# Routed attention kernel on one core: a written-out order of calls for each engine, in place of sixteen steps of one head each

### What does this kernel compute?

```python
xn = _layernorm(x)
q, k, v = ...                                   # 16, 4, 4 heads of 64
logits = (xn @ wr).reshape(B, N, H, K_NODES).transpose(0, 2, 1, 3)
tk_vals, tk_idx = jax.lax.top_k(logits, TOP_K)  # 2 of 4 nodes
tk_w = jax.nn.softmax(tk_vals, axis=-1)
m_i = member.astype(jnp.int32)
pos = jnp.cumsum(m_i, axis=2) - m_i
for n in range(K_NODES):
    c, s = cos_c[pos[..., n]], sin_c[pos[..., n]]
    qr = q * c + _rotate_half(q) * s
    kr = k * c + _rotate_half(k) * s
    scores = jnp.einsum('bhid,bhjd->bhij', qr, kr) * SCALE
    scores = jnp.where(causal[None, None] & member[..., n][:, :, None, :], scores, NEG)
    outs.append(jnp.einsum('bhij,bhjd->bhid', jax.nn.softmax(scores, axis=-1), v))
y = (tk_w[..., None] * jnp.take_along_axis(jnp.stack(outs, axis=3), tk_idx[..., None], axis=3)).sum(axis=3)
attn = y.transpose(0, 2, 1, 3).reshape(B, N, H * D) @ wo
s = jnp.einsum('btd,dm->btm', xn, Win) + bin_
g = jnp.einsum('btmh,mh->btm', jax.nn.relu(s[..., None] * W1 + b1), W2) + b2
out = x + attn + jnp.einsum('btm,md->btd', g, Wout) + bout
```

### Which lines change?

The calls themselves, their tiles and their shapes stay, and so does the number of each. What changes is the order in which each engine makes them. The step loop with its lags and step numbers is gone: each engine has one list for a whole sequence, and the lists cross the boundary between sequences at different heads (PE begins a sequence with `mix_values` of pair 4 and the last score part of the sequence before, DVE with `invert1` of its head 13, POOL with `scale` of its head 12). What runs over at the end of the last sequence stands in `finish`. Three calls take the count that they wait for as an argument, as it no longer follows from the step: `transpose_probs` (pairs whose output has left `p_pt`), `mix_values` (heads whose transposed weights are kept) and `project_out` (whose wait for `v_made` or `out_read` moved from the step loop into the call). The output's store and the reload of `x_out` on SP became two functions, with the same waits.

```diff
             def steps(b, par, more, more2):
...
+                if more2:
+                    load_ln(b + 2, par)
+                place(b, 3, par)
+                replicate(b, 3, par)
+                replicate(b, 4, par)
+                place(b, 2, par)
+                replicate(b, 5, par)
+                place(b, 4, par)
+                replicate(b, 6, par)
+                place(b, 5, par)
+                replicate(b, 7, par)
+                if more:
+                    place(b + 1, 0, 1 - par)
+                    replicate(b + 1, 0, 1 - par)
+                place(b, 7, par)
+                place(b, 6, par)
+                if more:
+                    place(b + 1, 1, 1 - par)
+                    replicate(b + 1, 1, 1 - par)
+                    replicate(b + 1, 2, 1 - par)
+                if not first(b):
+                    store(b - 1, 1 - par)
+                if more:
+                    load_out(b + 1, 1 - par)
 
...
 
-            def transpose_probs(b, g):
+            def transpose_probs(b, g, mixed):
                 G = b * NH + g
                 pe.wait_ge(probs_made, G + 1)
                 wait(pe, pt_made, G)
...
 
-            def mix_values(b, hp, par):
+            def mix_values(b, hp, par, turned):
 
                 H, vs = b * HP + hp, slice(D * (hp // 2), D * (hp // 2) + D)
-                pe.wait_ge(pt_made, 2 * H + 2)
+                pe.wait_ge(pt_made, b * NH + turned)
...
 
-            def project_out(b, par, part):
+            def project_out(b, par, part, more):
 
                 if part == 0:
+                    if more:
+                        pe.wait_ge(v_made, b + 3)
+                    else:
+                        pe.wait_ge(out_read, b)
                     pe.wait_ge(relu_made, HC * b + HC)
...
+            def steps(b, par, more, more2):
+                if not first(b):
+                    mix_values(b - 1, 4, 1 - par, 10)
+                    scores(b - 1, 7, 2)
+                    transpose_probs(b - 1, 10, 5)
+                scores(b, 0, 0)
+                if not first(b):
+                    transpose_probs(b - 1, 11, 5)
+                    mix_values(b - 1, 5, 1 - par, 12)
+                project_q(b, 2, par)
+                if not first(b):
+                    transpose_probs(b - 1, 12, 6)
+                scores(b, 0, 1)
+                if not first(b):
+                    transpose_probs(b - 1, 13, 6)
+                    mix_values(b - 1, 6, 1 - par, 14)
+                scores(b, 0, 2)
+                if more:
                     positions(b + 1, 1 - par)
-                if more and k == 2:
+                scores(b, 1, 0)
+                if not first(b):
+                    transpose_probs(b - 1, 14, 7)
+                project_q(b, 3, par)
+                scores(b, 1, 1)
+                scores(b, 1, 2)
+                if not first(b):
+                    transpose_probs(b - 1, 15, 7)
+                project_k(b, 2, par)
+                if more:
                     codes(b + 1, 1 - par)
-                if more and k == 3:
+                scores(b, 2, 0)
+                if not first(b):
+                    mix_values(b - 1, 7, 1 - par, 16)
+                if more:
                     transpose_positions(b + 1)
-                if more and TURN_STEP <= k < TURN_STEP + NG:
-                    turn(b + 1, k - TURN_STEP)
-                if more and k == TURN_STEP + NG:
+                scores(b, 2, 1)
+                project_q(b, 4, par)
+                if more:
+                    turn(b + 1, 0)
+                transpose_probs(b, 0, 0)
+                scores(b, 2, 2)
+                project_q(b, 5, par)
+                transpose_probs(b, 1, 0)
+                scores(b, 3, 0)
+                if more:
...
+                if more:
+                    turn(b + 1, 3)
+                project_k(b, 3, par)
+                mix_values(b, 1, par, 4)
+                scores(b, 4, 0)
+                scores(b, 4, 1)
+                if more:
                     values(b + 1, 1 - par)
-                if OUT_STEP <= k < OUT_STEP + 3 and not first(b):
-                    if k == OUT_STEP:
-                        if more:
-                            pe.wait_ge(v_made, b + 2)
-                        else:
-                            pe.wait_ge(out_read, b - 1)
-                    project_out(b - 1, 1 - par, k - OUT_STEP)
-                if k == OUT_STEP + 3 and not first(b):
+                project_q(b, 6, par)
+                transpose_probs(b, 4, 2)
+                scores(b, 4, 2)
+                transpose_probs(b, 5, 2)
+                if not first(b):
+                    project_out(b - 1, 1 - par, 0, more)
+                mix_values(b, 2, par, 6)
+                project_q(b, 7, par)
+                transpose_probs(b, 6, 3)
+                scores(b, 5, 0)
+                scores(b, 5, 1)
+                if not first(b):
+                    project_out(b - 1, 1 - par, 1, more)
+                transpose_probs(b, 7, 3)
+                scores(b, 5, 2)
+                if more:
+                    project_k(b + 1, 0, 1 - par)
+                if not first(b):
+                    project_out(b - 1, 1 - par, 2, more)
+                mix_values(b, 3, par, 8)
+                if more:
+                    project_q(b + 1, 0, 1 - par)
+                scores(b, 6, 0)
+                if not first(b):
                     transpose_out(b - 1)
...
+            def steps(b, par, more, more2):
+                keep_later(b, 0, 0)
+                if not first(b):
+                    keep_probsT(b - 1, 12)
+                keep_later(b, 0, 1)
+                if not first(b):
+                    keep_probsT(b - 1, 13)
+                    exps(b - 1, 14, 1)
+                    exps(b - 1, 15, 0)
+                    keep_yT(b - 1, 6, 1 - par)
+                keep_later(b, 0, 2)
+                if not first(b):
+                    exps(b - 1, 15, 1)
+                keep_later(b, 1, 0)
+                if not first(b):
+                    keep_probsT(b - 1, 14)
+                exps(b, 0, 0)
+                exps(b, 1, 0)
+                keep_later(b, 1, 1)
+                exps(b, 0, 1)
...
+                keep_later(b, 4, 0)
+                keep_later(b, 4, 1)
+                keep_yT(b, 1, par)
+                exps(b, 6, 0)
+                if more:
+                    keep_values(b + 1, 1 - par)
+                keep_probsT(b, 4)
+                exps(b, 6, 1)
+                keep_probsT(b, 5)
+                keep_later(b, 4, 2)
+                if more:
+                    absolutes(b + 1, 1 - par, 2)
+                    absolutes(b + 1, 1 - par, 3)
+                exps(b, 7, 1)
+                keep_yT(b, 2, par)
+                exps(b, 7, 0)
+                exps(b, 8, 0)
+                keep_probsT(b, 6)
+                keep_later(b, 5, 0)
+                if more:
+                    trig(b + 1, 1 - par)
+                keep_later(b, 5, 1)
+                exps(b, 8, 1)
+                keep_later(b, 5, 2)
+                exps(b, 9, 0)
+                keep_probsT(b, 7)
+                if more:
+                    keep_k(b + 1, 0)
...
+                relu(b, par, 0)
+                relu(b, par, 1)
...
+                relu(b, par, 3)
+                relu(b, par, 4)
+                relu(b, par, 5)
+                relu(b, par, 6)
+                relu(b, par, 7)
+                keep_later(b, 7, 1)
...
+            def steps(b, par, more, more2):
+                if more:
+                    route(b + 1, 1 - par, 3)
+                if not first(b):
+                    invert1(b - 1, 13)
+                if more:
+                    route(b + 1, 1 - par, 4)
+                if not first(b):
+                    weigh1(b - 1, 13, 1 - par)
+                    invert0(b - 1, 14)
+                if more:
+                    route(b + 1, 1 - par, 5)
+                if not first(b):
+                    combine(b - 1, 13)
+                multiply_q(b, 2)
+                merge(b, 0, 0)
+                merge(b, 0, 1)
+                if not first(b):
+                    invert1(b - 1, 14)
+                largest(b, 0, 1)
+                if not first(b):
+                    weigh1(b - 1, 14, 1 - par)
+                if more:
+                    route(b + 1, 1 - par, 6)
+                if not first(b):
+                    combine(b - 1, 14)
+                merge(b, 0, 2)
+                if more:
+                    route(b + 1, 1 - par, 7)
+                if not first(b):
+                    invert0(b - 1, 15)
+                largest(b, 0, 0)
+                if more:
+                    route(b + 1, 1 - par, 8)
+                if not first(b):
+                    invert1(b - 1, 15)
+                merge(b, 1, 0)
+                if not first(b):
+                    weigh1(b - 1, 15, 1 - par)
+                    combine(b - 1, 15)
```

(228 more changed lines are left out.)

292 lines of the change are left out of this document (130 added, 162 removed).

### What did one profiled run look like?

One profiled execution on the slowest core, in us unless ns is written; L12 is line 12 of the kernel. 1 busy time (PEld: TensorE's weight loads), 2 busy tenths in 40 slices (PEclk: granted clock), 3 DMA queues, 4 the chain that ended last, 5 costly groups with the idle time before them and its releaser, 6 DMA issues.

```text
span 2789.4 us, 66775 instructions
## 1 busy us (share of the span) xinstructions
PE 2338.8 (84%) x17506; PEld 1479.8 (53%) x17506; DVE 2133.7 (76%) x5446; ACT 2222.5 (80%) x6755; POOL 1741.5 (62%) x1803
## 2 busy tenths in 40 slices
PE   1788888888888888888888888888888888888897
PEld 0455555555555555555555555555555555555555
DVE  4687777787777878777887787877778777788775
ACT  2678787788888878888788887788888788888886
POOL 1566566665666666666666666666666666666674
PEclk9999999999999999999999999999999999999999
DMA  3322222222222222222222222222222222222220
GB/s 102 69 60 54 63 58 51 55 61 59 57 59 53 59 62 55 60 50 59 62 61 55 61 51 59 62 55 61 62 49 61 55 61 55 59 57 55 60 65 15
DMA packets 85057, 162.24 MB, mean 58 GB/s; under 512 B 21456, under 2 KB 47440, under 8 KB 84656
## 3 DMA queue, kind: packets, MB, share of 16 engines
q1 hardware_dynamic: 84656, 157.56, 24.4%
HBM read 14.87 MB, written 4.19 MB: 7 GB/s over the span
## 4 chain that ended last, share of the span: by engine, by line
ACT 30%; PE 25%; DVE 20%; issue 17%; DVEq 2%; POOL 2%; ACTq 1%; POOLq 0%; DMA 0%; SPq 0%
PE p_alt L440 6%; DVE merged L896 6%; PE p_sum L440 5%; ACT later L643 4%; ACT hT L636 4%; PE p_misc L479 3%; DVE neg_max L904 3%; ACT exp L658 3%; PE p_pt L468 3%; ACT exp L660 3%; ACT p_exp L658 2%; ACT probsT L667 2%; ACT p_exp L660 2%; ACT cs L630 2%; DVE probs L933 2%
## 5 line engine op out<-in xcount | busy, mean ns | idle before, releaser
L1099 POOL TENSOR_SCALAR scaled<-exp,recip,wslot 128x128 f32<-128x128 f32 (+1 forms) x1024 | 504.8, 504 | 960.5 <-DVE recip L912 954.5
L1081 POOL TENSOR_TENSOR prod_k<-k_sb,pair_cs 128x1024 f32<-128x1024 f32 x256 | 606.3, 2368 | 35.6 <-DMA pair_cs<-cs 35.2
L904 DVE TENSOR_REDUCE neg_max<-merged 128x4 f32<-128x1024 f32 (+1 forms) x512 | 475.2, 933 | 0.0
L440 PE MATMUL p_sum<-rot 64*128 64x256 f32 (+1 forms) x2048 | 437.7, 507 | 0.0
L440 PE MATMUL p_alt<-rot 64*128 64x512 f32 (+1 forms) x2048 | 435.8, 505 | 0.0
L658 ACT ACTIVATE exp<-merged,neg_max 128x256 f32<-128x256 f32 x512 | 260.4, 509 | 185.3 <-DVE neg_max L904 133.6
L885 DVE TENSOR_TENSOR prod_q<-p_qk,pair_cs 128x1024 f32<-128x1024 f32 x256 | 311.8, 1218 | 68.4 <-PE p_qk L409 66.3
L1090 POOL TENSOR_TENSOR rot<-prod_q 128x512 f32<-128x512 f32 x256 | 325.8, 1273 | 6.7 <-DVE prod_q L885 6.6
L1090 POOL TENSOR_TENSOR rot<-prod_k 128x512 f32<-128x512 f32 x256 | 325.8, 1273 | 0.0
L457 PE MATMUL p_pt<-cst,probs 128*128 128x128 f32 x1536 | 264.4, 282 | 53.8 <-ACT yT L678 38.4
L468 PE MATMUL p_pt<-probsT,v_sb 128*64 128x256 f32 (+1 forms) x2048 | 232.3, 349 | 80.5 <-ACT probsT L667 80.5
(11 more groups left out here) (144 smaller groups left out, 5096.7 us busy)
## 6 DMA issues: line engine op xcount, KB each, us to landing
pair_cs<-cs SPq DMA_DIRECT2D x1024, 128.0 KB, 2.3
code_pair<-code SPq DMA_DIRECT2D x512, 8.0 KB
x_ln<-in_L_attn_x_dram SPq DMA_DIRECT2D x32, 128.0 KB, 2.2
x_out<-in_L_attn_x_dram SPq DMA_DIRECT2D x32, 128.0 KB, 2.1
out_dram<-x_out SPq DMA_DIRECT2D x32, 128.0 KB, 1.9
wq_sb<-in_L_attn_wq_dram SPq DMA_DIRECT2D x1, 512.0 KB, 8.4
wo_sb<-in_L_attn_wo_dram SPq DMA_DIRECT2D x1, 512.0 KB, 6.1
cst<-shape_constants SPq DMA_DIRECT2D x1, 384.0 KB, 3.5
```

The source lines that it names most:

```text
L440: mm(to, q, key, start=(factor is code_pair), stop=False)
L904: nc.vector.tensor_reduce(neg_max[:, m, to], merged[:, m, cols].rearrange("p (a j) -> p a j", a=4), AX.X, ALU.max, negate=True).then_inc(m ...
L1081: tt(prod_k[:, :, :].rearrange("p c (s i) -> p c s i", s=2), k_sb[:, kv % 2].rearrange("p c (o i) -> p c o i", o=1).broadcast_to([128, 2, ...
L1099: ts(scaled[:, r, cols], exp0[:, r, cols], recip0[:, r, n:n + 1], wslot[:, par, n, g, 0:1], ALU.mult, ALU.mult).then_inc(scaled_made, 1)
```

### How long did it take before?

| | before |
|---|---|
| time, median of 3 runs | 2794.89 us (2792.94 to 2797.96) |
| profiled execution: time, span | 2791.21 us, 2789.4 us |
| mean granted PE clock, as a share of full speed | 0.965 |
| PE busy | 2338.8 us (84%) |
| ACT busy | 2222.5 us (80%) |
| DVE busy | 2133.7 us (76%) |
| POOL busy | 1741.5 us (62%) |
| chain that ended last, by engine | ACT 30%, PE 25%, DVE 20%, issue 17% |
| DMA, share of 16 engines, main queue | 24.4% |

### Did it help?

Run time went down by 8.8%.

| | before | after |
|---|---|---|
| time, median | 2796.43 us (2792.94 to 2798.37) | 2550.01 us (2547.38 to 2550.43) |
| ratio | | 0.9118, 95% interval 0.9102 to 0.9134 |
| profiled span | 2789.4 us | 2548.2 us |
| mean granted PE clock | 0.965 | 0.982 |

The account below looks back on a forecast made before the run. The prediction took the order of calls, no single engine, to bound the kernel. It summed 3.3 us of waits and 0.3 us of clock to 3.6 us x 31 sequences = 112 us, giving 2683 us, range 2600 to 2800 us.

Parts of the forecast that it names:

- No single engine bounds the kernel; the order does: Whole kernel: a sequence takes 84.5 us, while PE, the busiest engine, is busy for 72.2 of 84.8 us.
- Four waits of TensorE, for fractions, merges and rotated keys: PE's waits in each sequence: 234.8 us in 2600 us, 7.6 us a sequence, of which some 3.3 us comes back.
- a little under half: Share of PE's four waits, 7.6 us a sequence, that the change was expected to take back: some 3.3 us.
- short handovers in a ring of two score banks, which stay: PE's idle time outside the four waits: brief handovers between two score banks, expected to remain; no size given.
- A higher clock at the boundary: Start of a sequence, granted clock 0.84: PE pauses less there, so the clock rises, giving 0.3 us more a sequence.
- The tables and the feed-forward work stand where pairs already scored feed TensorE: Placement expected to help take back PE's waits; around the tables PE loses 2.0 us of 10.6; no separate gain given.
- The way to a slower kernel: Lists crossing the boundary at different heads: two 1.5 us stalls a sequence, 2 us gained, 31 us slower; slower chance 0.18.

Follow-up runs that it names:

- run 77: Not a run's label: of the 128 comparisons in a run of the kernel before, 77 began under a GpSimd addition; no separate time.

### Why was the prediction wrong?

The main cause of the 246 us: TensorE no longer waits for VectorE's fractions and hardly for its merges. The waits for the fractions (the fractional parts of angles for the next sequence's sine tables) and for the merges (the additions with which VectorE takes a score part out of its bank) fell from 189.4 us in 2600 us, 6.2 us a sequence, to 14.2 us in 2360, 0.5 us a sequence. Its idle time as a whole fell from 11.9 to 5.5 us a sequence.

The runs show that this comes from the orders of the engines together, and from no part of them that was tried alone. Taken back out of the kernel after one at a time, three parts cost 161 us (routing with norm, positions and codes), 351 us (the chain of the tables) and 278 us (the place of one score part in six of eight pairs, on TensorE alone), 790 us together, over three times the whole gain. Put alone into the kernel before, parts gave back little or lost: three VectorE placements took 21 us off; a projection or transposes between TensorE's score parts added 82 and 155 us; all side work (everything but the heads' own chain from projection to mixing) at its new places added 128 us. The heads' chain in its new order with the side work in its old places was slowest, 3179.7 us.

Point by point:

- "No single engine bounds the kernel; the order does": right. The instructions stayed the same in number, and the time fell by 8.8%.
- Four waits of TensorE, for fractions, merges and rotated keys, come to 7.6 us a sequence, and "a little under half" of that, 3.3 us, comes back: here the prediction failed. The sum is right, the share of it was too small, and no row had given that share. Of the 6.2 us for fractions and merges 5.7 us came back. The 1.5 us put down to the rotated keys were of another kind: they came 12 times in 31 sequences, only where the loop begins anew. There TensorE was idle for 49.6 us in all before (the same wait once more without a releaser taken in) and for 52.6 us after, so they stayed. Of its other waits, those for ScalarE's copies of the mixed values fell by 0.9 us a sequence (37.3 to 10.4 us) and short ones without a releaser by 0.3 us (10.4 us to none), and those for the transposed copies rose by 0.5 us (74.7 us in 2600, 89.1 in 2360).
- The rest of the idle time is "short handovers in a ring of two score banks, which stay": wrong, and part of the reason for the low share. The handovers were not a fixed cost of two banks. With two banks still, the waits for the merges fell from 3.7 to 0.5 us a sequence, with other work of TensorE between the score parts. With the first two score parts put directly behind each other again they were 3.4 us, and the time 2828 us.
- A higher clock at the boundary gives 0.3 us: too small. TensorE's busy time fell by 2338.8 - 2300.0 = 38.8 us over the run, about 1.2 us a sequence (0.9 in the stretch between start and end). The mean granted clock rose from 0.965 to 0.982, and 2338.8 x 0.965 / 0.982 = 2298 us, against the 2300.0 us measured. At the start of the sequence inside the loop body the granted clock was 0.80 in a stretch where TensorE was busy for 7.29 of 10.6 us; after, TensorE was busy there for 9.68 of 10.3 us and the granted clock was 1.00. Where the loop begins anew it was 0.84 before and 0.83 after.
- The tables and the feed-forward work stand where pairs already scored feed TensorE: partly. In the stretch of the sines TensorE was busy for 8.62 of 10.6 us before, and after for 10.00 of 10.00 us in the first half of such a stretch and 8.42 of 10.00 in the second; yet the two pairs of heads around it became 1.3 us longer, not shorter. The two pairs at the boundary between sequences became 3.8 us shorter, and the four others 5.1 us. In these four TensorE's idle time fell from 5.3 to 0.5 us a sequence; 2.4 us of it had been the wait for the fractions, which the prediction had counted.
- The way to a slower kernel, a fixed list that "holds back everything behind one late call": a true risk, told too small and of the wrong kernel. It was put at 31 us; the kernels with an order part old and part new that were slower than the kernel before were so by 29 to 383 us. The written-out order as a whole doesn't suffer from it.

The sum was therefore 3.6 us a sequence in place of 7.6, 112 us in place of 246, and the range ended 50 us too high.

Of the gain, VectorE's instructions that end with GpSimd's are at most a small part. The comparisons of the routing, one step of its slot numbers and the norm took 132.0 us before and 43.5 us after; with 75.8 us of that taken away alone, the kernel before was 21 us faster.

What stays open: whether a smaller set of moves made on all engines at once would give most of the 246 us. No run tried one. That the orders fit is shown by what undoing costs. Why the single losses have their sizes is known in part. With routing back the waits for the merges were 3.3 us a sequence. With the tables back, TensorE waited 194.3 us in 2600 us for VectorE's weights and 90.9 us for the fractions. With the score parts adjacent, the waits for the merges are 90 of the 278 us. The rest was not taken apart.

### What carries over to other kernels?

When several engines in program order are tied by short rings and none is full (here the busiest had 84%), look at each wait of the busiest one before setting it aside. Here a new order for all engines took away nearly all of TensorE's waits for fractions and merges (5.7 of 6.2 us a sequence), and nothing of its idle time where the loop begins anew. See how often a wait comes and where: 12 times in 31 sequences pointed to the loop, whatever engine the profile names. Change such an order on all engines together, from one timeline: a move on one engine, right in itself, can cost more than it could bring, as the calls behind it are held back too. A part that loses alone may still be needed in the whole, so judge it by taking it out of the finished order as well.

### What did the runs show of the hardware?

VectorE's small instructions on SBUF can last until a GpSimd instruction ends. Four comparisons of the kernel before (192 ns each in the kernel after) took 2.25 us beside two additions of GpSimd:

```profile
1096.28 2.25 DVE L833 TENSOR_SCALAR mem<-win 128x32 f32<-128x32 f32 x4
```

```profile
1095.78 1.27 POOL L1090 TENSOR_TENSOR rot<-prod_q 128x512 f32<-128x512 f32 x1
1097.01 1.27 POOL L1090 TENSOR_TENSOR rot<-prod_k 128x512 f32<-128x512 f32 x1
```

The first took 0.83 us and the second 1.31 us, and each ended 0.05 us behind an addition; the other two took 0.18 us each. Of the 128 comparisons of a run 77 began under a GpSimd addition before, and 47 of these took 0.48 to 1.32 us; after, none began so and none took over 0.21 us (starts and lengths of the trace compared).

The Trainium skill, page "SBUF — State Buffer", section "Who interferes with whom", says that a VectorE instruction in a 2-port mode contends with GpSimd, that the one issued first has the shared ports for the whole instruction and the other waits, and that a VectorE instruction with two SBUF inputs contends with a GpSimd instruction that reads SBUF. The traces agree for the comparison, for the norm (895 ns against 376 ns) and for the slot step, which has two SBUF inputs (858 ns against 209 ns). The long slot steps took 1.38 us and ended 0.07 us behind a multiplication of GpSimd.

The loop's start costs a hole that the order didn't close. Once in two sequences, 13 times in 100 to 2460 us, a few us behind the branch of each engine, TensorE stands idle for 2.2 us and VectorE for 2.7 us with no releaser. TensorE then waits 1.9 us more for VectorE, and the granted clock is 0.83 in the 10 us in which that wait lies. The loop of 14 turns has 13 such branches back. In the kernel after:

```profile
DVE mem L952 <- issue: 35.5, 13, 2.8
```

The Trainium skill, page "Runtime: NRT & Kernel Launch", section "Instruction fetch mechanics", says that a taken branch whose target isn't in the window of instructions at hand forces a fetch before execution goes on. The holes fit that; no run took the loop away, so it isn't shown.
